# Buffers of the DMA transposes placed at multiples of 512 bytes, other DMA issues moved from SyncE to ScalarE, and the order of work in a pair set anew

## The diff under test

Four things change. `p_sm`, `p_sg` and the arena, in which `p_tm`, `p_tg`, `o_s` and `o_t` lie, are allocated first, behind a filler of 96 words, and those buffers are the first in the arena, so that each begins at a multiple of 512 bytes. The issues of the moves of values (`move_values`), of the loads and of the stores go from SyncE to ScalarE, and SyncE issues only the transposes inside the loop. In each engine's order the steps of a pair are set anew. The number of matmuls, vector operations and DMAs stays.

```diff
+        to_512: sb("to_512", [P, 96], F32), then p_sm, p_sg and arena ahead of all other tensors
...
         taken[0] = 0
+        p_tm = in_arena(2 * H * T, F16).rearrange("p (k a h t) -> p k a h t", k=2, a=2, t=T)
+        p_tg = [in_arena(2 * (b1 - b0) * T, F16).rearrange("p (a b t) -> p a b t", a=2, t=T) for b0, b1 in G_BLOCKS]
+        o_s = in_arena(2 * NOC * P, F16).rearrange("p (a n) -> p a n", a=2)
+        o_t = in_arena(2 * NOC * T, F16).rearrange("p (a c t) -> p a c t", a=2, t=T)
+        o_n = in_arena(NOC * P, F32)
         g_s = [in_arena(4 * HS, F16).rearrange("p (a t h s) -> p a t h s", a=2, t=2, s=S) for n in range(2)]
...
-        p_tm = ...   (these five, behind probs and shifted)
...
 ring_uses
-        return [("ot", g - 4, 0), ("ym", m - 6, 0), ("g", lead, chunks[0]), ("g", lead, chunks[1]), *[("ct", g + 4, 0)] * (layer(g + 4) == 0 or n % PAIRS == CT_EXTRA),
-                ("g", lead, chunks[2]), ("kv", g + 2, 0), *[("v", j, k) for j, k in value_chunks(n)[0:1]], ("vp", g, 0), ("q", g + 2, 0),
-                ("yg", g - 4, 0), *[("v", j, k) for j, k in value_chunks(n)[1:2]]]
+        return [("g", lead, chunks[0]), ("ym", m - 6, 0), ("g", lead, chunks[1]), ("g", lead, chunks[2]), *[("ct", g + 4, 0)] * (layer(g + 4) == 0 or n % PAIRS == CT_EXTRA),
+                ("kv", g + 2, 0), ("q", g + 2, 0), ("vp", g, 0), *[("v", j, k) for j, k in value_chunks(n)[0:1]], ("yg", g - 4, 0),
+                *[("v", j, k) for j, k in value_chunks(n)[1:2]], ("ot", g - 2, 0)]
...
 SyncE, pair
                     turn_m(it, m - 2, 1)
-                if exists(it, m - 2) and part(m - 2) != 3:
-                    move_values(it, m - 2)
...
-                if layer(g + 4) == 0 and exists(it, g + 4) and exists(it + 1, g + 4):
-                    load(it, g + 4)
-                if layer(m - 6) == LAYERS - 1 and exists(it, m - 6):
-                    store(it, m - 6)
...
 ScalarE: move_values, load and store as SyncE had them, with act for sp
...
 ScalarE, pair
                     folded(it, n, lead, chunks[0])
+                if exists(it, m - 4):
+                    high_out(it, m - 4)
+                if layer(m - 6) == LAYERS - 1 and exists(it, m - 6):
+                    last_layer(it, n, m - 6)
+                    store(it, m - 6)
+                if exists(it, lead):
                     folded(it, n, lead, chunks[1])
-                if layer(g + 4) == 0 and exists(it, g + 4):
-                    turn_context(it, n, g + 4)
+                    folded(it, n, lead, chunks[2])
                 if exists(it, g):
                     exponential_g(it, g, 0)
                     high_g(it, g, 0)
-                if exists(it, lead):
-                    folded(it, n, lead, chunks[2])
+                if exists(it, m - 2) and part(m - 2) != 3:
+                    move_values(it, m - 2)
+                if layer(g + 4) == 0 and exists(it, g + 4):
+                    turn_context(it, n, g + 4)
                 if exists(it, g + 2):
                     keys_values(it, n, g + 2)
+                if layer(g + 4) == 0 and exists(it, g + 4) and exists(it + 1, g + 4):
+                    load(it, g + 4)
...
-                if layer(m - 4) == LAYERS - 1 and exists(it, m - 4):
-                    last_layer(it, n + 1, m - 4)
                 if exists(it, g - 2):
-                    turned(it, n + 1, g - 2)
-                if exists(it, m - 2):
-                    high_out(it, m - 2)
+                    turned(it, n, g - 2)
...
 GpSimd, pair
+                if exists(it, m):
+                    x_parts(it, m)
                 if exists(it, g):
                     inverse_norm(it, g)
...
-                if exists(it, g + 4):
-                    x_parts(it, g + 4)
                 if exists(it, g):
                     pack_values(it, g)
                 if exists(it, m):
                     low_part(it, m, 0)
-                if exists(it, m + 2):
-                    x_parts(it, m + 2)
+                if exists(it, g + 4):
+                    x_parts(it, g + 4)
...
 TensorE, pair
-                if exists(it, g - 4) or exists(it, m - 4):
-                    rest_and_turn(it, n, g - 4)
-                if exists(it, m - 6):
-                    output_m(it, n, m - 6)
                 if exists(it, g):
                     scores_g(it, g)
                 if exists(it, lead):
                     folded(it, n, lead, chunks[0])
+                if exists(it, m - 6):
+                    output_m(it, n, m - 6)
+                if exists(it, lead):
                     folded(it, n, lead, chunks[1])
+                    folded(it, n, lead, chunks[2])
...
+                if exists(it, g - 2) or exists(it, m - 2):
+                    rest_and_turn(it, n, g - 2)
```

More of the change, by code:

```diff
@@ L264, in sem @@
             return ctx.enter_context(nc.semaphore(name))
+        sb("to_512", [P, 96], F32)
+        p_sm = sb("p_sm", [P, 2, 2, HALF, P], F16)
+        p_sg = [sb(f"p_sg{k}", [P, 2, (b1 - b0) * P], F16) for k, (b0, b1) in enumerate(G_BLOCKS)]
+        arena = sb("arena", [P, ARENA], F32)
         wq_r = [sb(f"wq_r{n}", [P, 2, R, KVG, 4, GD], F16) for n in range(2)]
@@ L275, in build @@
         bo = sb("bo", [P, 2], F32)
-        arena = sb("arena", [P, ARENA], F32)
         taken = [0]
@@ L310, in build @@
         probs_flat, shifted_flat = [t.rearrange("p h s -> p (h s)") for t in (probs, shifted)]
[L311 to L315, removed]
         ident = sb("ident", [P, P], F32)
@@ L359, in build @@
         v_mha = v_tile + [v_fourth]
-        p_sm = sb("p_sm", [P, 2, 2, HALF, P], F16)
-        p_sg = [sb(f"p_sg{k}", [P, 2, (b1 - b0) * P], F16) for k, (b0, b1) in enumerate(G_BLOCKS)]
         ms = sb("ms", [P, 2], F32)
@@ L486, in turn_m @@
                              p_sm[:, half].rearrange("p a h s -> p (a h s)"), transpose=True).then_inc(sems[name], 16)
[L488 to L505, removed]
             def turn_out(it, m):
@@ L518, in turn_out @@
                              o_s[:, :, :].rearrange("p a n -> p (a n)"), transpose=True).then_inc(sems["turned_o"], 16)
[L520 to L531, removed]
             def pair(it, n):
@@ L672, in pair @@
                     low_part(it, g, 0)
-                if layer(g + 4) == 0 and part(g + 4) == 3 and exists(it, g + 4):
-                    context_parts(it, g + 4)
                 if exists(it, g + 2):
@@ L678, in pair @@
                     low_part(it, g, 1)
-                if exists(it, g + 4):
-                    x_parts(it, g + 4)
+                if layer(g + 4) == 0 and part(g + 4) == 3 and exists(it, g + 4):
+                    context_parts(it, g + 4)
                 if exists(it, g):
@@ L733, in _, with move_values, load, store @@
             fold_high(1)
+            def move_values(it, m):
+                a, e = PART_OF[part(m)]
+                act.wait_ge(sems["v_lo"], at("v_lo", it, m, 2))
+                act.nop(nofuse=True)
+                fourth = m - 2 * (part(m) + 1)
+                if exists(it, fourth):
+                    act.wait_ge(sems["om_raw"], at("om_raw", it, fourth, 2))
+                    act.nop(nofuse=True)
+                moved = m - (2 if part(m) else 4)
+                if exists(it, moved):
+                    act.wait_ge(sems["v_moved"], at("v_moved", it, moved, 16))
+                    act.nop(nofuse=True)
+                act.dma_start(v_fourth[a:e].rearrange("p a h d -> p (a h d)"),
+                             v_mha[tile_of(m)][S:S + e - a].rearrange("p a h d -> p (a h d)")).then_inc(sems["v_moved"], 16)
+            def load(it, e):
+                st, n = stream(e), round_of(it, e) + 1
+                act.wait_ge(sems["x_in"], at("x_in", it, e, 1))
+                act.dma_start(x_nat[st][:, :], x_d[n * STREAMS + st, :, :]).then_inc(load_x[st], 16)
+                act.wait_ge(sems["ct_raw"], at("ct_raw", it, e, 1))
+                act.dma_start(ctx_nat[st][:, :], ctx_d[n * STREAMS + st, :, :]).then_inc(load_c[st], 16)
+            def store(it, m):
+                act.wait_ge(sems["out"], at("out", it, m, 1))
+                act.dma_start(out_d[round_of(it, m) * STREAMS + stream(m), :, :], y_out[stream(m)][:, :]).then_inc(stored[stream(m)], 16)
             def turn_context(it, n, g):
@@ L861, in pair @@
                     high_g(it, g, 1)
-                for j, k in value_chunks(n)[0:1]:
-                    if exists(it, j):
-                        values(it, n, j, k)
                 if exists(it, g + 2):
@@ L868, in pair @@
                     picked_values(it, n, g)
+                for j, k in value_chunks(n)[0:1]:
+                    if exists(it, j):
+                        values(it, n, j, k)
                 if exists(it, m):
@@ L1145, in pair @@
                 if exists(it, m - 4):
-                    normalise_m(it, n, m - 4, 1)
+                    normalise_m(it, n - 1, m - 4, 1)
                 if exists(it, g):
                     maximum_g(it, g)
```

(25 more changed lines are left out.)

## What the kernel has to compute

```python
def gqa(x, cond, wq, wk, wv, wo, norm_w):            # layers 0 and 2
    xn = rmsnorm(x, norm_w)
    q = (xn @ wq).reshape(B, T, 4, 4, 8)
    k, v = [(cond @ w).reshape(B, S, 4, 8) for w in (wk, wv)]
    attn = softmax(einsum('btgrd,bsgd->bgrts', q, k) / sqrt(8))
    return x + einsum('bgrts,bsgd->btgrd', attn, v).reshape(B, T, 128) @ wo

def mha(x, cond, mask_A, mask_B, Wq, Wk, Wv, Wo, bo, tok_A, tok_B):   # layers 1 and 3
    q, k, v = heads(x @ Wq), heads(cond @ Wk), heads(cond @ Wv)       # 16 heads of 64
    logits = q @ k.T / 8 + col_bias                                   # -20 * (1 - mask) on chosen tokens
    return x + (softmax(logits) @ v).reshape(B, T, 1024) @ Wo + bo
```

## Where the time went without the edit

| what | value |
|---|---|
| time, median of three | 1936.2 us |
| the profiled execution, its span in the trace | 1937.18 us, 1934.6 us |
| granted TensorE clock, mean | 0.973 |
| TensorE matmul busy (PE) | 1813.3 us, 94% |
| TensorE weight load busy (PEld) | 1567.9 us, 81% |
| VectorE busy (DVE) | 1622.0 us, 84% |
| GpSimd busy (POOL) | 1508.7 us, 78% |
| ScalarE busy (ACT) | 1422.5 us, 74% |
| DMA queue q1, share of 16 engines' span | 99.4% |
| DMA packets, of them under 512 bytes | 1168206, 1140246 |

### Its profile

How to read it: one execution, slowest core, us unless ns; L and a number is a source line. 1 busy time by engine, 2 the same in 40 slices (tenths; PEclk the granted TensorE clock), 3 DMA queues, 4 the chain that set the end, 5 groups by cost and what they waited for, 6 DMA issues and landing times.

```text
span 1934.6 us, 72375 instructions
## 1 busy us (share of the span) xinstructions
PE 1813.3 (94%) x28144; PEld 1567.9 (81%) x28272; DVE 1622.0 (84%) x3322; ACT 1422.5 (74%) x2539; POOL 1508.7 (78%) x1880
## 2 busy tenths in 40 slices
PE   5699999999999999999999999999999999999995
PEld 5578888888888888888888888888888888888874
DVE  7688988898888998888888988888888898888873
ACT  3477777777877777777777777777877777777762
POOL 3478887788878888888888888788887888888863
PEclk7699999999999999999999999999999999999997
DMA  5289999999999999999999999999999999999995
GB/s 163 53 144 168 172 174 168 174 159 174 170 174 171 179 173 175 175 170 172 174 174 178 170 170 172 171 166 174 166 173 174 171 170 169 164 172 171 164 167 109
DMA packets 1168206, 320.31 MB, mean 166 GB/s; under 512 B 1140246, under 2 KB 1164124, under 8 KB 1167868
## 3 DMA queue, kind: packets, MB, share of 16 engines
q1 hardware_dynamic: 1167868, 315.69, 99.4%
HBM read 15.93 MB, written 4.19 MB: 10 GB/s over the span
## 4 chain that ended last, share of the span: by engine, by line
PE 68%; SPq 12%; DMA 6%; POOL 4%; issue 4%; DVE 2%; ACT 2%; ACTq 0%; POOLq 0%
PE ring L1205 36%; PE sc L1342 8%; SPq L485 6%; PE o_ps L1205 6%; DMA arena<-arena 5%; PE ring L1414 4%; PE o_ps L1360 4%; PE sc L1325 3%; SPq L517 2%; SPq L471 2%; PE sc L1340 1%; PE ring L1400 1%; SPq L504 1%; POOL p_sm L640 1%; PE ring L1276 1%
## 5 line engine op out<-in xcount | busy, mean ns | idle before, releaser
L635 POOL TENSOR_TENSOR p_sg<-arena,p_sg 128x512 f16<-128x512 f32 (+1 forms) x256 | 347.7, 1358 | 195.4 <-ACT p_sg L702 195.3
L1205 PE MATMUL ring<-ctx_four,m_w 128*128 128x154 f16 x6144 | 463.8, 230 | 0.8 <-DVE v_tile L898 0.6
L1205 PEld LDWEIGHTS ring<-ctx_four,m_w 128*128 128x128 f16 x6144 | 427.2, 96 | 1.5 <-DVE v_tile L898 0.8
L1080 DVE TENSOR_TENSOR arena<-sc,row_max 128x616 f32<-128x616 f32 (+2 forms) x512 | 407.0, 795 | 8.9
L640 POOL TENSOR_TENSOR p_sm<-arena,p_sm 128x616 f16<-128x616 f32 x256 | 337.8, 1320 | 40.5 <-ACT p_sm L702 40.4
L702 ACT ACTIVATE arena<-ring 128x462 f16<-128x462 f32 (+1 forms) x384 | 196.5, 512 | 182.0 <-PE ring L1205 181.9
L663 POOL TENSOR_TENSOR arena<-arena 128x1024 f16<-128x1024 f32 x128 | 273.9, 2140 | 17.7 <-ACT arena L702 17.7
L1205 PE MATMUL ring<-wv_m,ctx_four 128*103 128x512 f16 (+1 forms) x1152 | 280.1, 379 | 0.2
L1342 PE MATMUL sc<-arena,x_s 128*128 128x512 f16 (+1 forms) x1152 | 262.2, 336 | 6.8
L1059 DVE TENSOR_TENSOR arena<-ring,arena 128x462 f16<-128x462 f32 (+1 forms) x384 | 222.5, 579 | 14.3 <-ACT arena L702 9.0
L1077 DVE TENSOR_REDUCE row_max<-sc 128x6 f32<-128x462 f32 (+2 forms) x384 | 225.0, 586 | 6.0 <-PE sc L1342 4.9
(11 more groups left out here) (165 smaller groups left out, 3702.3 us busy)
## 6 DMA issues: line engine op xcount, KB each, us to landing
v_fourth<-v_tile SPq DMA_DIRECT2D x64, 105.6 KB
ctx_nat<-in_ctx_dram SPq DMA_DIRECT2D x64, 77.0 KB
x_nat<-in_x_dram SPq DMA_DIRECT2D x64, 64.0 KB, 2.6
arena<-p_sg SPq DMA_TRANSPOSE x256, 4.0
arena<-p_sm SPq DMA_TRANSPOSE x256, 4.8
out_dram<-y_out SPq DMA_DIRECT2D x64, 64.0 KB, 2.3
v_fourth<-v_tile SPq DMA_DIRECT2D x32, 101.6 KB
arena<-in_L_xattn_Wk_dram SPq DMA_DIRECT2D x2, 1024.0 KB, 5.9
```

Source lines behind the costliest of these rows:

```text
L635: pool.tensor_tensor(p_sg[k][:, LO, 0:e - a], probs_flat[:, a:e], p_sg[k][:, HI, 0:e - a], ALU.subtract).then_inc(sems["pg_lo"], 1)
L1080: dve.tensor_tensor(shifted[:, hs, :], s_view[:, hs, :], row_max[:, hs].unsqueeze(2).to_broadcast([P, hs.stop - hs.start, S]), ALU.subtrac ...
L1205: ins = pe.matmul(out, a, b, start=(n == 0), stop=(n == len(passes) - 1))
```

## Measured

Faster: a run takes 3.2% less time than it did.

The changed kernel takes 1873.86 us (median; 1872.89 to 1876.23). Over before the ratio is 0.968, with a 95% interval of 0.9654 to 0.9706: 3.2% faster, 63 us under the 1937.1 us that the kernel before took in the same series. The profiled execution's span is 1872.3 us.

The account below looks back on a forecast made before the run. TensorE was taken to bound the long middle, with the DMA engines right beside it. From 1936 us, 38 us of waits and 4 us of other idle time were taken off, giving 1894 us, range 1866 to 1932 us.

Parts of the forecast that it names:

- TensorE bounds the middle, with the DMA engines beside it: Two 250 us stretches of the long middle: TensorE busy 243.48 and 240.09 us, DMA share 1.06 and 1.07.
- No change that leaves the matmuls as they are can gain more than TensorE's idle time, 57 us between 150 and 1900 us: Middle: TensorE idles 6.5 to 9.9 us per 250 us, about 57 us in all, the most that can go there.
- The 47 us of waits for the transposed output will go: TensorE's waits before the output projection, 22.4 us, and the last layer's projection, 24.9 us; four fifths of 47.3 us go.
- Three sides, a later request, a freed SyncE and quicker transposes: Projection asks later, SyncE drops moves (0.77 us) and stores (0.36 us), aligned transposes may quicken: 38 us together.
- If the transposes get quicker, the DMA queue no longer sets the pace: Transposes on aligned buffers: if quicker, the DMA queue, as full as TensorE, stops setting the pace; no size of its own.
- Moving the issues off SyncE helps, and ScalarE has room: ScalarE, busy 194.31 of 250 us, takes issues of about 1.2 us per 14.5 us pair, freeing SyncE ahead of the transposes.
- The rival named in the prediction, a ScalarE held up by moves and loads: ScalarE's order: waits delay the softmax, a pair lengthens 0.3 us, over some 120 pairs giving 1970 us; chance of slower 0.09.

## Looking back

### Why the time fell, and why the sum of the prediction came near it by another way

The largest cause is the alignment of the transposes' sources, and it is enough by itself. With the buffers moved and nothing else changed the kernel took 1865.6 us instead of 1936.3 us, a ratio of 0.9632 (0.9616 to 0.9648): 71 us, more than the 63 us that the whole change gains (1873.9 against 1937.1 us). With only the sources `p_sm`, `p_sg` and `o_s` 64 bytes past a multiple of 512 it took 1935.7 us again; with only the destinations off, 1868.1 us; with everything 256 bytes off, 1866.2 us.

It is not the only way to most of the gain. With the new order and ScalarE's issues, but the buffers where they were, the kernel took 1888.3 us, 48 us less than before: put into that kernel, alignment is worth 14 us. The parts remove the same waits of TensorE, and each is worth much less where another has been there first.

How it acts is seen at SyncE's queue and at the DMA engines. These are the transposes of `p_sm` and of m's output between 150 and 1830 us (count, min/median/max ns of an issue, first and last start) in the kernel before, then with alignment alone:

```profile
L485 SPq DMA_TRANSPOSE arena<-p_sm x237: 1533/2261/3675, 149.2 to 1828.7; - x119
L517 SPq DMA_TRANSPOSE arena<-arena x118: 1747/2938/3841, 154.3 to 1820.6; - x118
```

```profile
L486 SPq DMA_TRANSPOSE arena<-p_sm x247: 1480/1616/3583, 150.0 to 1829.5; - x124
L518 SPq DMA_TRANSPOSE arena<-arena x123: 1585/2109/4237, 152.6 to 1820.7; - x123
...
q1 hardware_dynamic: 1167868, 315.69, 90.2%
```

The same packets and bytes in SyncE's DMA queue (q1) took 90.2% of 16 engines' span of 1865.0 us, 1682 us, where they took 99.4% of 1934.6 us, 1923 us: one eighth less. The median issue of a transpose of `p_sm` fell from 2.26 to 1.62 us and that of the output from 2.94 to 2.11 us, so the transposed output lands before TensorE asks for it: TensorE's waits for it fell from 47.3 to 1.6 us. The issues of the transposes of `p_sg` got little shorter (1.44 to 1.37 us). The three sources were not moved one by one. The Trainium skill, page "DMA: Bandwidth & Descriptors", section "How a descriptor splits into AXI transactions", says that a transaction has to start at a multiple of 256 bytes, and that a descriptor which does not begin at one spends beats on bytes that are fetched and not used. The runs agree: 256 bytes past 512 cost nothing, 64 bytes on the reading side cost 70 us, and on the writing side next to nothing (1868.1 us; its ratio 0.966 and the 0.9632 of full alignment have intervals that overlap). That it is these transactions that take the time no trace here shows.

Point by point:

- *TensorE bounds the middle, with the DMA engines beside it.* Right as a description. But the DMA side (a share of 1.06 and 1.07 in two stretches) was the cause of TensorE's waits, and not a second limit that would stay: with alignment alone the share between 150 and 1830 us fell from 1.05 to 0.95 and the waits went. Whether the full queue or each slow transpose by itself held TensorE up these runs don't tell apart; in the finished kernel the share is 0.99 and 1.00, without such waits.
- *No change that leaves the matmuls as they are can gain more than TensorE's idle time, 57 us between 150 and 1900 us.* This step failed. The whole change gained 63 us, alignment alone 71 us, and alignment with the new order, without ScalarE's issues, 81 us (1852.4 us against 1933.0 us of the kernel before on the same chip). Time that counts as busy fell too: with the same 28144 matmul records PE busy went from 1813.3 to 1794.5 us with alignment alone, 18.8 us, and idle time from 121.3 to 70.5 us (the span less PE busy), 50.8 us. The Trainium skill, page "Trainium Kernel Development and Optimization", section "Performance Expectations", calls matmul busy time a bad metric for how close a kernel is to its roofline; these two numbers bear that out. In the middle the granted clock was 1.00 in both, and a matmul record took 63.1 ns before and 62.6 ns after on average; what made the difference no trace shows.
- *The 47 us of waits for the transposed output will go.* Right, they are gone, and they were the right place to look.
- *Three sides, a later request, a freed SyncE and quicker transposes, take away four fifths of these waits together, 38 us.* Too small, since it priced the waits and not the parts. The order alone gave 39.5 us (1896.8 us), alignment alone 71 us, the two together 81 us. On top of alignment the order gives only from a ratio of 0.9632 to 0.9578, about 10 us.
- *If the transposes get quicker, the DMA queue no longer sets the pace.* This stood third and without a number of its own, and it was the largest term: 71 us.
- *Moving the issues off SyncE helps, and ScalarE has room.* Wrong in the finished kernel. Alone the move gave 6 us (ratio 0.9969), with the new order on unaligned buffers 9 us (1896.8 to 1888.3 us), but with order and alignment it costs 21.5 us: 1852.4 us with the issues on SyncE, 1873.9 us with them on ScalarE. By the ratios to the kernel before in each series (0.9578 and 0.968) it is 20 us. The prediction's 1.2 us of issues in a pair was right as an average: moves, loads and stores at their medians come to 1.1 us. What counts is where they stand. The loads stand directly ahead of an exponential on which the next steps wait, and there ScalarE idles for 50.3 us in all; in the last round, with moves and stores but no loads, the pairs were as short as with the issues on SyncE (0.01 us in 16 pairs). The rival named in the prediction, a ScalarE held up by moves and loads, was there, by the loads; it lengthened a pair by 0.16 us on average (19.9 us in 125 pairs) and not by 0.3 us, and it was hidden under a larger gain.

So the forecast of 1894 us came within some 20 us of the measured 1873.9 us by luck in part: two errors offset each other. The alignment was left without a price, so that the kernel with order and alignment came out 42 us below the forecast, and the cost of ScalarE's issues was left out too, which took 21.5 us back.

Some things stay open. Alignment with ScalarE's issues on the old order was not run, nor the finished kernel with the loads alone back on SyncE. And why the issue of one load takes 1.46 us in one pair and 0.33 us in the next isn't shown by the trace; on SyncE, in the kernel before, it ranged from 0.33 to 1.59 us too.

### What to carry to other kernels

When a DMA queue's share is near 1, look at where the sources of its DMA transposes begin before moving work around: here placing the buffers at multiples of 512 bytes, behind a filler of 96 words, gained 3.7% alone. Try the parts of a bundled change one by one, each alone and each left out: here alignment was worth 71 us alone, and 14 us where order and ScalarE's issues stood already, and the issues on ScalarE took back about a quarter of what the other two gained together. An average of 76% busy does not say that an engine has room for issues; look at what stands behind the issue in that engine's order.

### What was not expected of the hardware

- The start of a transpose's source counts, the start of its destination hardly: 64 bytes off took the kernel to 1935.7 us on the source side and to 1868.1 us on the destination side, against 1865.6 us with both aligned.
- While ScalarE issued two loads (1.46 and 0.41 us), the exponential behind them in its order did not begin: ScalarE was idle for 1.63 us in that pair. A pair with loads got up to 0.97 us longer; a round without loads, but with moves and stores issued by ScalarE, got 0.01 us longer.
